# A graph layer with six experts: first graph over two queues in row parts, its norm on VectorE, bias sums in another bank, new orders

## Chip, core and metric

The kernel runs on one core of a Trainium2 chip. The metric is the time of one execution on the device in microseconds (us), as the median of several executions. The engines are TensorE (PE, with its weight loads PEld), VectorE (DVE), ScalarE (ACT), GpSimd (POOL) and SyncE (SP), which here only issues transfers.

## What is computed

There are 8 graphs of 1024 nodes with 128 features each. All arrays are float32. Cut to what matters:

```python
xn = (x - mean(x)) / sqrt(var(x) + 1e-5)              # layer norm over the 128 features
h  = (1 + eps) * xn + adj @ xn                        # adj: 8 x 1024 x 1024
x  = x + relu(h @ W1 + b1) @ W2 + b2                  # 128 -> 256 -> 128
xn = layernorm(x)
p  = softmax(relu(xn @ rw1 + rb1) @ rw2 + rb2)        # 6 experts, the best two are kept
w  = softmax(top two of p)
e_i = relu(relu(xn @ ew1[i] + eb1[i]) @ ew2[i] + eb2[i]) @ ew3[i] + eb3[i]
x  = x + sum over the two of w * e_i
```

## The kernel before

Work is cut into 16 tiles of 512 nodes (t = 0 to 15, two to a graph). For a tile, adj has 512 rows of 1024 columns, 2 MB. It is loaded into `raw` as four column quarters, each into 32 partitions (quarter q into partitions 32q to 32q + 31). GpSimd adds 1 + eps onto the diagonal (`add_diagonal`, two or four instructions a tile), and VectorE transposes blocks of 32 x 32 within partitions (`transpose_adj`, 8 steps m per tile) into a ring of four blocks `adjT`. From tile 2 on, ScalarE rounds each block to a high part (`adj_high`), GpSimd makes the low part (`adj_low`), and TensorE multiplies in three passes (`aggregate`, helper `three_pass`, L996 to L998). Tiles 0 and 1 (`F32_TILES`) skip the split: their blocks are multiplied in full float32 with `xn_first` (L1009), which lies in the output buffer `y`. All eight steps of a tile sum into the bank FA.

After a tile's eighth step come `h_hi` (ScalarE, L831) and `h_lo` (VectorE, L571), the products with W1 in two halves (`gin1`, three passes), `h1` (ScalarE, L839), the product with W2 (`gin2`, L1039), `residual` and `ln2_stats` (VectorE, L588, L595), `moments2`, `offset2`, `norm2` (ScalarE) with `rsqrt2` on GpSimd, the transposition `xn2_transposed` (L1046), `x_hi` and `x_lo`, `router1`, `logits` (L1062), the gates (`less_max`, `top_two`, `gate_parts`, `turn_gates` on VectorE), and for each of six experts `expert1`, `expert_h1` (ScalarE), `h1_low` (GpSimd for even experts, VectorE for odd), `expert2`, `expert_gate` (VectorE, L617) and `expert3` (L1097). Gates go out to memory (`write_gates`, L297) and come back spread over all partitions (`read_gates`, L317); `read_gate_parts` (L306) fetches parts for `expert_biases` (L1106), which adds `c_stack`, the summed bias terms. `c_stack` is made once: `sum_biases` (TensorE, L1114) needs e3 and writes the bank z2[0], `split_bias_terms` (VectorE) takes it, `bias_terms_in_rows` writes z2[1] and `copy_bias_terms` (L694) reads that. expert2 uses z2 too, so `expert2(0, 0)` waits for the copy.

Layer norm of a tile's nodes for aggregation is `ln1_stats` (VectorE), `moments1` (ScalarE), `rsqrt1` (GpSimd), `offset1` and `norm1` (ScalarE, L816).

The order is written out by hand for each engine: a prologue of single steps, then a loop over i in which the steps of tiles i - 1 to i + 5 are interleaved. A step called out of its range does nothing. Engines wait for each other by semaphores only, and each works strictly in the order written. Transfers are issued by SyncE in its own order, and some at the start by ScalarE before its first computation. An issue occupies the issuing engine's sequencer, and what stands behind it on that engine waits.

At the start TensorE warms up with `keep_busy(16)` (L1129) after the first x has come. e1 and e2 (the first two expert weights), W1 and rw1 are loaded into `gate_all` and split into high parts by ScalarE (`weight_high`, L906) and low parts by GpSimd (`weight_low`, L465).

Of the kernel before, what the change touches and what calls it, by code (L numbers as in the profile page):

```python
# [11 lines left out]
P = 128  # L12
# [6 lines left out]
def build(nc, x, adj, eps, W1, b1, W2, b2, rw1, rb1, rw2, rb2, ew1, eb1, ew2, eb2, ew3, eb3, out):  # L19
# [22 lines left out]

    ctx = ExitStack()
    with ctx:
# [10 lines left out]
        half_neg = sb("half_neg", [P, HB])  # L55
# [83 lines left out]
        s_raw0 = sem("adj_in_first_half")  # L139
# [80 lines left out]

        class Steps:
# [17 lines left out]
        def load_first_adj(queue, quarters, m_half):  # L239

            n = QC // 2
            src = adj[0, 0:TN, :].rearrange("(k i) (q a c) -> q a i k c", i=32, q=Q, a=2)
            for q in quarters:
                dst = raw[32 * q:32 * q + 32, 0, 0:RB * QC].rearrange("p (k a c) -> p a k c", a=2, c=n)
                queue.dma_start(dst[:, m_half], src[q, m_half]).then_inc((s_raw0, s_raw[0])[m_half], 16)
# [13 lines left out]

        BIAS_LOADS, WEIGHT_LOADS = 5, 4  # L260
# [4 lines left out]
        def _(sp):  # L265
            @in_turn
            def load_x_perm(t):
                if t in (2, 3):
                    sp.wait_ge(s_norm1, t - 1)
# [50 lines left out]
            def reload_adj(t):  # L320
                if t >= 2:
                    sp.wait_ge(s_tp, (t - 1) * MB)
                if t == 0:
                    load_first_adj(sp, (2, 3), 0)
                    load_x_perm(1)
                    load_first_adj(sp, (2, 3), 1)
                else:
                    load_adj(sp, t, range(Q))
# [16 lines left out]
            def load_e1():  # L345
                sp.dma_start(e1_raw, ew1.rearrange("e d h -> d e h")).then_inc(s_wraw[2], 16)

            def load_e2():
                sp.dma_start(e2_raw, ew2.rearrange("e d h -> d e h")).then_inc(s_wraw[3], 16)

# [4 lines left out]
            load_x(0)  # L355
            load_x_perm(0)
            load_e1()
            load_W1()
            load_x_perm(1)
# [9 lines left out]
            load_x_perm(4)  # L369
            load_x(1)  # L370
            load_x(2)
            reload_adj(3)
# [19 lines left out]
        def _(pool):  # L392
# [6 lines left out]
            @in_turn  # L399
            def rsqrt1(t):  # L400
                pool.wait_ge(s_ve1, t + 1)
                nc.gpsimd.tensor_tensor(rstd1[:, t % 2], ve1[:, t % 2], half_neg[:, :], ALU.pow).then_inc(s_rstd1, 1)
# [17 lines left out]
            def add_diagonal(t, i):  # L420
                if t == 0:

                    if i == 0:
                        pool.wait_ge(s_eye, 1)
                    pool.wait_ge((s_raw0, s_raw[0])[i], 16 * Q)
                    for part in range(2):
                        diagonal(0, part, i * HB, i * HB + HB)
                else:
                    pool.wait_ge(s_raw[t % 2], (t // 2 + 1) * (16 * Q))
# [37 lines left out]
            rsqrt1(0)  # L467
            add_diagonal(0, 0)
            rsqrt1(1)
            weight_low(0)  # L470
            add_diagonal(0, 1)
            add_b2(0)
            add_diagonal(1, 0)
            add_diagonal(1, 1)
            weight_low(1)
            rsqrt1(2)
            weight_low(2)
            rsqrt2(0)
# [755 lines left out]
```

## Time and profile before

| | us |
|---|---|
| median of 3 runs | 453.21 |
| lowest, highest | 453.16, 455.53 |
| the profiled execution | 453.85 |
| its span, first to last instruction | 452.1 |
| TensorE busy | 424.0 |
| VectorE busy | 353.0 |
| ScalarE busy | 328.7 |
| GpSimd busy | 302.9 |

All durations in the argument are from the one profiled execution. A matmul's recorded duration overlaps the next one's, so the distance between starts is what one costs. A 128x128 float32 matmul has two records. In a timeline row "x16" means 16 records merged, with the time from the first start to the last end. "idle before" is the time for which the engine did nothing before a row, and the arrow names what ended it. "SPq" and "ACTq" are the sequencers that issue transfers. In windows PEclk is the granted clock as a share of 2.4 GHz.

### The profile page before, as it was taken

The page shows a single profiled execution, that of the slowest core. Times are in us where ns is not written, and L with a number is a line of the kernel's source. Part 1 is how long each engine was busy: PE and PEld are TensorE (multiplying, and loading weights), DVE is VectorE, ACT ScalarE, POOL GpSimd, SP SyncE. Part 2 cuts the span into 40 slices and gives each one's busy share as a digit, 9 for nine tenths or more (in the row PEclk, how much of TensorE's full clock was granted, in tenths as well). Part 3 has the DMA queues.
Part 4 walks back from the last instruction along what each step waited for, and adds up shares of the span by engine and source line. Part 5 has one row for each costly group of instructions (what it writes and reads, how often), then busy time and mean ns, then how long its engine had stood idle before and what let it go on. Part 6 is the DMA issues. An engine that isn't in the chain of part 4 may idle for free.

```text
span 452.1 us, 7902 instructions
## 1 busy us (share of the span) xinstructions
PE 424.0 (94%) x2414; PEld 355.2 (79%) x2414; DVE 353.0 (78%) x1017; ACT 328.7 (73%) x771; POOL 302.9 (67%) x267
## 2 busy tenths in 40 slices
PE   3488978999999999999999999999999999999996
PEld 3234657788888888888888888888888888887886
DVE  2357987989699897979798897979798895656843
ACT  1429877698878879798878779788878786566541
POOL 0417985988777886878787887878887865512221
PEclk9689899999999999999999999999999999999999
DMA  8999949968485867769684867769595123232261
GB/s 196 223 221 225 218 102 229 215 203 180 129 207 129 228 128 228 141 203 197 184 188 111 236 131 229 136 209 191 191 197 169 40 65 129 59 113 65 106 197 48
DMA packets 78054, 74.55 MB, mean 165 GB/s; under 512 B 9352, under 2 KB 71580, under 8 KB 78012
## 3 DMA queue, kind: packets, MB, share of 16 engines
q1 hardware_dynamic: 75282, 72.73, 65.5%
q10 hardware_dynamic: 2730, 1.32, 1.3%
q8 instruction: 19, 0.31, 0.3%
q14 instruction: 23, 0.19, 0.1%
HBM read 69.25 MB, written 4.78 MB: 164 GB/s over the span
## 4 chain that ended last, share of the span: by engine, by line
PE 71%; DMA 8%; DVE 7%; SPq 7%; issue 2%; POOL 2%; ACT 2%; ACTq 0%; POOLq 0%
PE bank L996 15%; PE bank L1097 14%; PE bank L997 14%; PE bank L998 14%; PE bank L1039 6%; DMA raw<-adj 5%; PE bank L1009 4%; DMA gate_all<-gate_rows 3%; SPq L297 3%; PE bank L1062 2%; SPq L250 2%; PE bank L1106 2%; PE bank L1046 1%; DVE h2e L617 1%; DVE weighed L664 1%
## 5 line engine op out<-in xcount | busy, mean ns | idle before, releaser
L441 POOL TENSOR_TENSOR adj_lo<-adjT,adj_hi 128x512 fp32r<-128x512 f32 x112 | 144.6, 1295 | 23.7 <-ACT adj_hi L788 23.7
L448 POOL TENSOR_TENSOR h1e_lo<-h1e,h1e_hi 128x512 fp32r<-128x512 f32 x48 | 62.8, 1309 | 65.4 <-ACT h1e L899 65.3
L617 DVE SCALAR_TENSOR_TENSOR h2e<-bank,neg_eb,gate_all 128x512 f32<-128x512 f32 x96 | 70.0, 729 | 34.6 <-DMA gate_all<-gate_rows 24.3
L553 DVE STREAM_TRANSPOSE adjT<-raw 128x512 f32<-128x512 f32 x128 | 86.7, 692 | 10.9 <-POOL raw L417 5.9
L1097 PEld LDWEIGHTS bank<-e_sb,h2e 128*128 128x128 f32 x768 | 92.1, 192 | 3.0
L1097 PE MATMUL bank<-e_sb,h2e 128*128 128x128 f32 x768 | 93.7, 275 | 0.0
L898 ACT ACTIVATE h1e_hi<-bank,bias_cols 128x512 fp32r<-128x512 f32 x96 | 65.7, 684 | 37.2 <-PE bank L998 37.0
L788 ACT ACTIVATE adj_hi<-adjT 128x512 fp32r<-128x512 f32 x112 | 68.2, 625 | 1.7 <-DVE adjT L553 1.7
L899 ACT ACTIVATE h1e<-bank,bias_cols 128x512 f32<-128x512 f32 x96 | 65.3, 680 | 0.0
L996 PE MATMUL bank<-adj_hi,xn_lo 128*128 128x512 f32 x112 | 46.9, 419 | 1.3 <-POOL adj_lo L441 1.2
L607 DVE TENSOR_TENSOR h1e_lo<-h1e,h1e_hi 128x512 fp32r<-128x512 f32 x48 | 39.5, 823 | 6.9 <-ACT h1e L899 6.5
L998 PE MATMUL bank<-adj_hi,xn_hi 128*128 128x512 f32 x112 | 44.2, 394 | 0.0
L997 PE MATMUL bank<-adj_lo,xn_hi 128*128 128x512 f32 x112 | 44.1, 394 | 0.0
L996 PE MATMUL bank<-h1e_hi,e_lo 128*128 128x512 f32 x96 | 40.0, 416 | 2.7 <-DVE c_stack L694 1.0
L996 PE MATMUL bank<-xT_hi,e_lo 128*128 128x512 f32 x96 | 40.1, 418 | 0.4 <-ACT h1e L899 0.4
L997 PE MATMUL bank<-xT_lo,e_hi 128*128 128x512 f32 x96 | 38.2, 398 | 0.0
L997 PE MATMUL bank<-h1e_lo,e_hi 128*128 128x512 f32 x96 | 37.9, 395 | 0.0
L998 PE MATMUL bank<-h1e_hi,e_hi 128*128 128x512 f32 x96 | 37.8, 394 | 0.0
L998 PE MATMUL bank<-xT_hi,e_hi 128*128 128x512 f32 x96 | 37.7, 393 | 0.0
L417 POOL TENSOR_TENSOR raw<-raw,eps_eye 128x256 f32<-128x256 f32 (+1 forms) x34 | 24.2, 715 | 17.9 <-DMA raw<-adj 17.9
L1039 PEld LDWEIGHTS bank<-W_sb,h1T 128*128 128x128 f32 x256 | 30.9, 192 | 2.8 <-issue 1.3
L1039 PE MATMUL bank<-W_sb,h1T 128*128 128x128 f32 x256 | 31.3, 276 | 0.9 <-ACT h1T L839 0.9
(116 smaller groups left out, 794.6 us busy)
## 6 DMA issues: line engine op xcount, KB each, us to landing
raw<-adj SPq DMA_DIRECT2D x60, 512.0 KB, 9.4
gate_all<-gate_rows SPq DMA_DIRECT2D x48, 512.0 KB, 5.2
x<-x SPq DMA_DIRECT2D x16, 256.0 KB, 3.1
y_out<-y SPq DMA_DIRECT2D x16, 256.0 KB, 2.4
x_perm<-x SPq DMA_DIRECT2D x60, 64.0 KB, 2.1
raw<-adj ACTq DMA_DIRECT2D x4, 256.0 KB, 7.5
raw<-adj SPq DMA_DIRECT2D x4, 256.0 KB, 7.9
gate_rows<-gatesT SPq DMA_DIRECT2D x64, 9.0 KB
```

The lines of the kernel that those rows point to most:

```text
L441: nc.gpsimd.tensor_tensor(adj_lo[:, n % SLOTS, :], adjT[:, n % RING, :], adj_hi[:, n % SLOTS, :].bitcast(F32), ALU.subtract).then_inc(s_ad ...
L448: nc.gpsimd.tensor_tensor(h1e_lo[:, e % 2, :], h1e[:, e % 2, :], h1e_hi[:, e % 2, :].bitcast(F32), ALU.subtract).then_inc(s_h1lo["pool"], 1)
L553: v_.transpose(adjT[:, n % RING, :].rearrange("p (k i) -> p k i", i=32), src).then_inc(s_tp, 1)
L617: v_.scalar_tensor_tensor(out=h2e[:, e % 2, :], in0=z2[e % 2][:, :], scalar=neg_eb2[:, e:e + 1], in1=gate_all[:, t % 2, e, :], op0=ALU.max ...
L788: nc.scalar.activation(adj_hi[:, n % SLOTS, :], adjT[:, n % RING, :], copy).then_inc(s_adjhi, 1)
L898: nc.scalar.activation(h1e_hi[:, e % 2, :], z1[e % 2][:, :], ACT.Relu, bias=eb1_col[:, e:e + 1])
L899: nc.scalar.activation(h1e[:, e % 2, :], z1[e % 2][:, :], ACT.Relu, bias=eb1_col[:, e:e + 1]) \
L996: mm(dst, w_lo, m_hi, start=start, stop=False)
L997: mm(dst, w_hi, m_lo, start=False, stop=False)
L998: return mm(dst, w_hi, m_hi, start=False, stop=stop)
L1039: last = mm(FC[:, n], h1T[:, c, n], W2_sb[:, c, :], start=(c == 0), stop=(c == NH - 1))
L1097: last = mm(acc[:, n], h2e[:, e % 2, n], e3_sb[:, e, :], start=(e == 0 and k == 0), stop=False, skip_group_check=True)
```

## The change

It has five parts.

- The first graph tiles (t = 0 and 1) are loaded in row parts, four for tile 0 and two for tile 1 (`ROW_PARTS`), quarters 0 and 1 by ScalarE's queue and 2 and 3 by SyncE's (`load_first_rows`). Packets are 1 KB instead of 512 bytes for tile 0. Tile 2 is split over the queues as well (after `s_tp` has reached 8 on ScalarE's). Later tiles stay with SyncE. A step of a first tile now covers `parts` column blocks of one row part, so that its sums go into a part of FA's columns: TensorE issues 4 matmuls of 128 columns (tile 0) or 2 of 256 (tile 1) in place of one of 512.
- The norm of the first graph is made by VectorE (`first_variance`, `norm_first`) with one power instruction on GpSimd (`rsqrt_first`); `moments1`, `offset1`, `norm1`, `rsqrt1` start at tile 2.
- `sum_biases` and `bias_terms_in_rows` write into `acc`, the bank of the third expert layer, and the wait for `c_stack` moves from `expert2(0, 0)` to `expert3(0, 0)`.
- e1 and e2 are loaded by ScalarE's queue; x of tile 0 (`load_x(0)`) moves behind tile 1 of the graph.
- All orders, of prologue and loop, are new on each engine. Warm-up is `keep_busy(18)` and waits for eps instead of x.

```diff
+    ROW_PARTS = (4, 2)
+    DIAGONALS_FIRST = sum(ROW_PARTS)
...
+        def step_of(t, s):
+            parts = ROW_PARTS[t] if t < F32_TILES else 1
+            part, m = divmod(s, MB // parts)
+            return parts, part, m * parts
...
-        def load_first_adj(queue, quarters, m_half):
+        def load_first_rows(queue, t, quarters, part):
+            n = ROW_PARTS[t]
+            rows, size = TN // n, RB // n * QC
+            src = adj[0, t * TN + part * rows:t * TN + (part + 1) * rows, :] \
+                .rearrange("(k i) (q c) -> q i k c", i=32, q=Q)
             for q in quarters:
+                dst = raw[32 * q:32 * q + 32, t, part * size:(part + 1) * size].rearrange("p (k c) -> p k c", c=QC)
+                queue.dma_start(dst, src[q]).then_inc(s_raw_first[t][part], 16)
...
             sp.dma_start(eps_col[:, :], ...).then_inc(s_eps, 16)
-            load_x(0)
             load_x_perm(0)
-            load_e1()
+            load_x_perm(1)
+            reload_adj(0)
             load_W1()
-            load_x_perm(1)
             load_weights()
-            load_e2()
             load_rw1()
-            reload_adj(0)
             reload_adj(1)
             load_x_perm(2)
+            load_x(0)
+            load_e3()
             load_x_perm(3)
             reload_adj(2)
-            load_e3()
...
-            for i in range(0, NT + 3):
+            for i in range(0, NT + 2):
                 reload_adj(i + 4)
+                read_gate_parts(i - 1)
                 write_gates(i)
-                store_y(i - 3)
-                read_gate_parts(i - 1)
                 load_x_perm(i + 5)
                 read_gates(i, 0)
                 read_gates(i, 1)
+                store_y(i - 2)
                 read_gates(i, 2)
                 load_x(i + 3)
...
 # GpSimd
-            rsqrt1(0)
             add_diagonal(0, 0)
-            rsqrt1(1)
-            weight_low(0)
+            rsqrt_first()
             add_diagonal(0, 1)
+            add_diagonal(1, 0)
+            weight_low(0)
             add_b2(0)
...
             for i in range(0, NT):
                 adj_low(i + 2, 6)
-                rsqrt2(i + 1)
                 adj_low(i + 2, 7)
+                h1_low(i, 0)
                 adj_low(i + 3, 0)
...
                 adj_low(i + 3, 5)
                 h1_low(i, 4)
+                xn_low(i + 4)
+                rsqrt2(i + 2)
...
 # VectorE
+            def norm_first():
+                dve.wait_ge(s_rstd_first, 1)
+                for m in range(MB):
+                    h, k = divmod(m, HB)
+                    one = v_.tensor_scalar(xn_first[:, m, :], x_perm[:, m, :], mv1[:, h, k, 0:1], rstd1[:, h, k:k + 1],
+                                           ALU.subtract, ALU.mult)
...
             transpose_adj(0, 7)
+            transpose_adj(1, 0)
+            transpose_adj(1, 1)
             h_lo(0)
+            transpose_adj(1, 2)
+            transpose_adj(1, 3)
             ln1_stats(2)
-            transpose_adj(1, 0)
-            ln1_stats(3)
             residual(0)
             ln2_stats(0)
...
 # ScalarE
-            load_x_quarters(act, 0, (0, 1))
-            load_first_adj(act, (0, 1), 0)
-            load_x_quarters(act, 1, (0, 1))
-            load_first_adj(act, (0, 1), 1)
+            for t in range(F32_TILES):
+                load_x_quarters(act, t, (0, 1))
+            for part in range(ROW_PARTS[0]):
+                load_first_rows(act, 0, (0, 1), part)
             load_biases(act)
+            for part in range(ROW_PARTS[1]):
+                load_first_rows(act, 1, (0, 1), part)
+            load_e1(act)
+            load_e2(act)
+            act.wait_ge(s_tp, MB)
+            load_adj(act, 2, (0, 1))
             weight_high(0)
-            moments1(0)
-            offset1(0)
-            norm1(0)
-            weight_high(1)
-            moments1(1)
-            offset1(1)
-            norm1(1)
-            weight_high(2)
             h_hi(0)
             h1(0, 0)
             h1(0, 1)
             moments1(2)
+            weight_high(1)
+            weight_high(2)
             weight_high(3)
             offset1(2)
+            moments2(0)
             norm1(2)
-            moments2(0)
+            offset2(0)
             xn_high(2)
             moments1(3)
-            offset2(0)
             norm2(0)
...
 # TensorE
-                    mm(FA[:, :], xn_first[:, m, :], adjT[:, n % RING, :], start=(m == 0),
-                       stop=(m == MB - 1)).then_inc(s_agg, 1)
+                    w = TN // parts
+                    for i in range(parts):
+                        last = mm(FA[:, part * w:(part + 1) * w], xn_first[:, m + i, :],
+                                  adjT[:, n % RING, i * w:(i + 1) * w], start=(m + i == 0), stop=(m + i == MB - 1))
+                    last.then_inc(s_agg, 1)
...
-            pe.wait_ge(s_xp[0], 16 * Q)
-            keep_busy(16)
+            pe.wait_ge(s_eps, 16)
+            keep_busy(18)
...
             aggregate(1, 1)
+            sum_biases()
             aggregate(1, 2)
...
+            aggregate(1, 7)
+            xn2_transposed(0)
+            bias_terms_in_rows()
             router1(0)
-            aggregate(1, 7)
             expert1(0, 0)
+            logits(0)
             expert1(0, 1)
-            logits(0)
-            sum_biases()
+            aggregate(2, 0)
             gin1(1, 0)
-            aggregate(2, 0)
+            expert2(0, 0)
```

## Rows read from the trace of the kernel before

**Rows 1.** The page, part 1: busy us, share of the span, instructions

```profile
PE 424.0 (94%) x2414; PEld 355.2 (79%) x2414; DVE 353.0 (78%) x1017; ACT 328.7 (73%) x771; POOL 302.9 (67%) x267
```

**Rows 2.** Windows, middle of the span: busy us per engine, clock, DMA share, GB/s

```profile
160.00:378.00 218.00, 217.82 (x1285) 188.25 (x1284) 188.84 (x512) 178.25 (x415) 171.90 (x146) 1.00 0.65 168
```

**Rows 3.** Timeline of TensorE to 50 us: start, us, line, idle before and releaser

```profile
7.20 6.14 PE L1129 MATMUL bank<-ident 128*128 128x128 f32 x32 [7.20 <-DMA x_perm<-x]
20.08 9.91 PE L1009 MATMUL bank<-adjT,y 128*128 128x512 f32 x16 [6.74 <-DVE adjT L553]
...
31.50 0.47 PE L996 MATMUL bank<-hT_hi,W_lo 128*128 128x512 f32 x1 [1.33 <-DVE hT_lo L571]
...
33.99 2.02 PE L1039 MATMUL bank<-W_sb,h1T 128*128 128x128 f32 x16 [0.87 <-ACT h1T L839]
...
45.58 0.79 PE L996 MATMUL bank<-xT_hi,e_lo 128*128 128x512 f32 x1
...
48.19 1.48 PE L1114 MATMUL bank<-bias_cols,e_sb 128*128 128x1 f32 x12
```

**Rows 4.** TensorE's waits, whole span: total us, times, longest us

```profile
PE bank L1009 <- DVE adjT L553: 8.6, 2, 6.7
...
PE bank L996 <- DVE xT_lo L581: 1.1, 1, 1.1
PE bank L996 <- DVE c_stack L694: 1.0, 1, 1.0
PE bank L996 <- DVE h1e_lo L607: 1.0, 1, 1.0
```

**Rows 5.** Windows of the start, columns as in rows 2

```profile
4.00:12.00 8.00, 4.80 (x22) 4.83 (x23) 1.69 (x10) 1.98 (x4) 0.51 (x1) 1.00 1.15 266
20.00:24.00 4.00, 3.92 (x5) 1.85 (x6) 2.55 (x5) 3.23 (x9) 2.93 (x5) 0.50 1.11 212
25.00:25.50 0.50, 0.50 (x2) 0.16 (x1) 0.00 (x0) 0.00 (x0) 0.00 (x0) 0.50 1.10 244
...
26.00:28.00 2.00, 2.00 (x6) 0.92 (x5) 1.00 (x2) 0.00 (x0) 0.00 (x0) 1.00 1.11 205
```

**Rows 6.** Transfers up to 19.1 us by queue: packets, MB, share

```profile
q1 hardware_dynamic: 5541, 2.64, 70.7%
q10 hardware_dynamic: 2730, 1.32, 30.7%
```

**Rows 7.** Timeline of all engines to 42 us, columns as in rows 3

```profile
7.46 1.28 ACT L906 ACT_TABLE_LOAD   x1 [7.46 <-issue]
...
10.81 0.42 ACT L906 ACTIVATE W_hi<-gate_all 128x256 fp32r<-128x256 f32 x1 [2.06 <-DMA gate_all<-L_gnn_W]
...
14.53 4.55 SPq L237 DMA_DIRECT2D raw<-adj  x4
...
20.14 0.73 POOL L465 TENSOR_TENSOR W_lo<-gate_all,W_hi 128x256 fp32r<-128x256 f32 x1
...
30.03 0.60 ACT L831 ACTIVATE hT_hi<-bank 128x512 fp32r<-128x512 f32 x1 [6.50 <-PE bank L1009]
...
30.66 0.69 DVE L571 TENSOR_TENSOR hT_lo<-bank,hT_hi 128x512 fp32r<-128x512 f32 x1 [3.35 <-ACT hT_hi L831]
...
31.44 1.20 SPq L352 DMA_DIRECT2D e_sb<-L_ffn_expert_w  x1
...
36.77 0.87 DVE L595 BATCH_NORM_STATS2 bn<-x 128x6 f32<-128x128 f32 x4
...
40.46 1.65 ACT L866 ACTIVATE xn<-x,off,rstd 128x128 f32<-128x128 f32 x4
```

**Rows 8.** The page, part 5: the transposes of a graph block, count, busy, mean ns

```profile
L553 DVE STREAM_TRANSPOSE adjT<-raw 128x512 f32<-128x512 f32 x128 | 86.7, 692 | 10.9 <-POOL raw L417 5.9
```

**Rows 9.** Timeline of GpSimd, steady state, columns as in rows 3

```profile
208.84 1.02 POOL L435 TENSOR_TENSOR rstd<-ve,half_neg 128x4 f32<-128x4 f32 x1
```

**Rows 10.** Timeline of TensorE, steady state and end, columns as in rows 3

```profile
212.87 0.39 PE L996 MATMUL bank<-adj_hi,xn_lo 128*128 128x512 f32 x1
...
438.63 0.50 PE L996 MATMUL bank<-h1e_hi,e_lo 128*128 128x512 f32 x1 [0.50 <-DVE h2e L617]
```

More of the change, by code:

```diff
@@ L138, in build @@
         s_eye = sem("eps_eye_ready")
-        s_raw0 = sem("adj_in_first_half")
+        s_raw_first = [[sem(f"adj_in_{t}_rows_{r}") for r in range(n)] for t, n in enumerate(ROW_PARTS)]
+        s_ve_first = sem("first_variances_ready")
+        s_rstd_first = sem("first_rstd_ready")
+        s_norm_first = sem("first_x_normed")
         s_raw = [sem("adj_in_even"), sem("adj_in_odd")]
@@ L424, in add_diagonal @@
                         pool.wait_ge(s_eye, 1)
-                    pool.wait_ge((s_raw0, s_raw[0])[i], 16 * Q)
-                    for part in range(2):
-                        diagonal(0, part, i * HB, i * HB + HB)
+                    for part in ((0,), (1, 2, 3))[i]:
+                        pool.wait_ge(s_raw_first[0][part], 16 * Q)
+                        diagonal(0, part // 2, part % 2 * HB, part % 2 * HB + HB)
+                elif t == 1:
+                    pool.wait_ge(s_raw_first[1][i], 16 * Q)
+                    diagonal(1, i, 0, MB)
                 else:
-                    pool.wait_ge(s_raw[t % 2], (t // 2 + 1) * (16 * Q))
+                    pool.wait_ge(s_raw[t % 2], t // 2 * (16 * Q))
                     diagonal(t, i, 0, MB)
@@ L685, in split_bias_terms @@
                 steps = Steps(dve, s_c, 0)
-                steps.then(TT(cT[:, :], z2[0][:, 0:E], eb3_col, ALU.add))
+                steps.then(TT(cT[:, :], acc[:, P:P + E], eb3_col, ALU.add))
                 steps.then(v_.tensor_copy(cT_hi[:, :], cT[:, :]))
@@ L726, in _ @@
             transpose_adj(1, 7)
+            split_bias_terms()
             x_lo(0)
@@ L776, in _ @@
                 ln2_stats(i + 2)
+                expert_gate(i, 2)
+                gate_parts(i + 1)
+                turn_gates(i + 1)
+                expert_gate(i, 3)
+                h1_low(i, 5)
         @block.scalar
@@ L967, in _ @@
                 expert_h1(i, 0)
-                adj_high(i + 3, 1)
+                adj_high(i + 3, 0)
                 x_hi(i + 1)
                 h_hi(i + 2)
+                adj_high(i + 3, 1)
+                expert_h1(i, 1)
+                moments1(i + 4)
+                router_hidden(i + 1)
                 adj_high(i + 3, 2)
-                expert_h1(i, 1)
-                router_hidden(i + 1)
                 adj_high(i + 3, 3)
                 offset1(i + 4)
+                adj_high(i + 3, 4)
                 expert_h1(i, 2)
-                adj_high(i + 3, 4)
+                exp_logits(i + 1)
+                norm1(i + 4)
+                h1(i + 2, 0)
+                h1(i + 2, 1)
                 adj_high(i + 3, 5)
-                norm1(i + 4)
-                exp_logits(i + 1)
-                h1(i + 2, 0)
-                xn_high(i + 4)
-                h1(i + 2, 1)
                 expert_h1(i, 3)
@@ L986, in _ @@
                 adj_high(i + 3, 6)
-                moments1(i + 5)
+                exp_difference(i + 1)
+                xn_high(i + 4)
                 adj_high(i + 3, 7)
-                exp_difference(i + 1)
         @block.tensor
@@ L1113, in sum_biases @@
                 for e in range(E):
-                    last = mm(z2[0][:, e:e + 1], e3_sb[:, e, :], eb2_col[:, e:e + 1], start=True, stop=True)
+                    last = mm(acc[:, P + e:P + e + 1], e3_sb[:, e, :], eb2_col[:, e:e + 1], start=True, stop=True)
                 last.then_inc(s_setup_pe, 1)
```

247 lines of the change are left out of this document (124 added, 123 removed).

## Prediction

> **What bounds the kernel now.** I read busy times first, then windows, then TensorE's timeline, then who released it. TensorE is busy for 424.0 of 452.1 us [rows 1]. From 160 to 378 us it is busy 217.82 of 218 us at the full clock, while VectorE has 188.8, ScalarE 178.3 and GpSimd 171.9 us of work [rows 2]. There a reorder can gain nearly nothing. It can only open a gap. So the gain must come from the two ends.
>
> The start is long. TensorE's first useful matmul comes at 20.08 us, after 6.74 us in which it waited for a block of the first graph; the 6.14 us of matmuls before are warm-up. The first 8 blocks end at 30.0, the first projection (gin1) begins at 31.50, gin2 ends at 33.99 + 2.02 = 36.0, and the first expert matmul starts at 45.58 [rows 3]. That last start is my mark: up to it I follow the new order step by step. Before it TensorE waits 8.6 us in two pieces for transposed blocks, after it 1.0 us for c_stack (the bias sums) and 1.0 us for h1e_lo [rows 4].
>
> **What the transfers allow.** Between 20 and 24 us only SyncE's queue carries the graph, at 212 GB/s, and later at 205. From 4 to 12 us, where both queues carry data, it is 266. At 25.0 us the load passes from quarter 1 (partitions 32 to 63) to quarter 2 (64 to 95): the half microsecond in which packets of both are under way shows 244, and then it is 205 again [rows 5]. So both halves at once move more than one half. In the new start ScalarE's queue loads quarters 0 and 1 and SyncE's 2 and 3, together. The trace has no such stretch over whole graphs. I bound the rate by 205 and 285 GB/s (266 and some for longer packets; an estimate) and take 260, near the 266 row and above the short 244.
>
> The Trainium skill (SBUF — State Buffer, "Can I just issue two DMAs to hit both halves?") says no: two transfers at once, one from partition 0 and one from 64, gained 6%. By that rule the rate is 218 and the sum below ends at 451 instead of 448. The trace speaks against it with 244 and 266, over short or mixed stretches.
>
> **Part 1, first tile.** By 19.1 us the queues had moved 2.64 + 1.32 = 3.96 MB [rows 6]; taking off 8 us at 266 and 7.1 us at some 220 leaves 0.27 MB by 4 us. So x (0.52 MB), now first, is in at about 4.9 us, and a fourth of graph tile 0 (0.52 MB) every 2.0 us after it: 6.9, 8.9, 10.9 and 13.0. Eight transposes of 0.69 us [rows 8] follow the parts, so the 8 steps end near 17.5 instead of 30.0. A step is now 4 matmuls of 128 columns. 16 records of that width take 2.02 us in gin2 (8 matmuls), so 4 take 0.9 to 1.0, as the 0.86 us of a step of 512 columns: no change. Norms on VectorE (8 instructions, between 0.15 and 0.9 us each if they queue behind GpSimd, an estimate from the spread of small instructions) lie in this slack. Warm-up (18 pairs of matmuls instead of 16) now waits for eps alone and starts some 3 us earlier, beside the transfers, at no cost. All this is 12.5 us early, but it isn't what counts next.
>
> **Part 2, ScalarE's queue of issues decides.** gin1(0) needs W1_hi and hT_hi, both made by ScalarE, and ScalarE now first issues x, tile 0, biases, tile 1, e1, e2 and half of tile 2. A queue doesn't take issues without end: by 19.1 us SyncE had issued 7489 packets (counted from the code up to tile 1) and 5541 had moved, and its four issues of tile 1 took 4.55 us [rows 6, 7]. So about 1,950 may be open. ScalarE has 5141 packets to issue, so 3,190 must have moved before it is free: x, both its halves of tiles 0 and 1, and 0.3 MB of e1, 2.7 MB. With equal shares that is 5.4 MB in all, 4.85 MB after x: 4.9 + 4.85/0.26 = 23.5 us (28.6 at 205, 21.9 at 285). Then its table load 1.28, W1_hi 0.42, hT_hi 0.60, hT_lo 0.69 (W1_lo, 0.73 on GpSimd, beside them) [rows 7]: gin1 starts at 26.6 instead of 31.5, 4.9 us earlier. The h_lo on VectorE now stands behind two transposes of tile 1, whose first half needs 4.4 MB: 19.9 us, plus diagonal and transposes, 22. W1_lo stands behind the first diagonal of tile 1 on GpSimd in the same way, 20.6 + 0.73. Both are hidden by ScalarE; without that cover gin1 would start at 24. SyncE drops e1, e2 and the first x2 from before the graph, which is why its halves keep pace.
>
> **Part 3, the clock.** Now TensorE idles from about 17.5 to 26.6. It idled from 13.3 to 20.1 before, and then ran at half clock (0.50, 1.2 GHz) until 25.7, full from 26 on [rows 5]. So gin1 (1.4 us) and 0.8 us of gin2 double: 2.2 us lost. It can be none if the clock stays, so 0 to 2.2; I take 2.2 as the same gap is in the rows. gin2 ends at 26.6 + (36.0 - 31.5) + 2.2 = 33.3, 2.7 us early.
>
> **Part 4, to the mark.** TensorE then has tile 1's 8 steps (8 x 0.86) and the moved bias sums (1.5), 8.4 us: 41.7. Bias sums need e3, in SyncE's queue after 3.6 MB: 7.2 MB in all, 30.6 us, in time (at 205 it is 37.5 and stops TensorE for 2 us). The other chain: residual 0.69, statistics 0.87 + 0.38, moments 0.5, then on ScalarE norm1(2) 1.65 (as L866 [rows 7]), offset2 0.85, xn_high 0.6, moments1(3) 0.5, norm2(0) 1.65 = 7.7 us to 41.0. So it is TensorE. Transposition 0.4, xT_hi 0.6, xT_lo 0.7 with hand-offs 0.2, router 0.7: the first expert matmul at 44.3, 1.3 us early, but with the bias sums (1.5, at 48.19 before [rows 3]) done: 2.8 us gained.
>
> **Part 5, after the mark.** expert2(0,0) no longer waits for c_stack: 1.0 us. It asks it of expert3(0,0), far behind. h1_low(0,1) on VectorE moves ahead of the gates: up to 1.0 us; I take 0.9 [rows 4], as the expert's activations on ScalarE still come first. Weights' low parts, adj_low and xn_low are the same instructions and move with the rest.
>
> **Part 6, the end.** gates of the last tile: SyncE now reads them before storing y and before the gate parts, 1.2 us of issues less on the chain, which ends the 0.50 us wait at 438.63 [rows 10] with its refill: 0.7 us. logits come one expert3 earlier too, which then adds nothing.
>
> **Sum.** 2.8 + 1.0 + 0.9 + 0.7 = 5.4 us. The profiled execution took 453.85 us (span 452.1 and 1.75 around it), 0.64 over the median of 453.21. So 453.85 - 5.4 = 448.45 profiled, **447.8 us** as a median.
>
> **Rivals.**
> *Faster still.* 285 GB/s frees ScalarE 1.6 us earlier, the clock stays full (2.2), and the wait for xT_lo (1.1 [rows 4]) goes: 447.8 - 4.9 = 442.9. For it: the waits after the mark stem from a start that the new orders take apart. Against: GpSimd and VectorE have the same work there, and the gap before gin1 is in the sum.
> *One rate.* If two queues move no more than one (205), ScalarE is free 5.1 us later: 447.8 + 5.1 = 452.9, no change that can be told. For it: rows at 212 and 205. Against: 244 and 266.
> *Slower, a gap in each tile.* In steady state GpSimd's rstd2 now stands ahead of adj_low(.., 6). Before, rstd starts at 208.84 and takes 1.02 [rows 9]; so the moved adj_low (1.29) ends at 211.2, and TensorE wants it at 212.87 [rows 10]: 1.7 us of slack. If in the new orders the statistics come over 1.7 us later, every further microsecond is one per tile. At 2.3 us it is 0.6 us for 14 tiles, 8.4: 456.2. Against: VectorE's place for them hardly changes.
> *It doesn't do what it says.* An early tile 0 that waits for ScalarE is in the sum already; it is one-rate's case if that queue is deeper in debt.
>
> **How the numbers follow.** This kernel's measurement tells 0.5% (2.3 us) from no change: below 450.9 is faster, above 455.5 slower. Forecast (444.5 to 450.9) 0.42; faster still 0.28; one rate 0.17; gap 0.10; 0.03 for a gain by causes not named. Faster 0.73, same 0.17, slower 0.10. The range leaves out the gap and the far end of "faster still": 441.5 to 453.0, which takes in the bounds 205 and 285.
>
> **What would show it.** Windows from 5 to 23 us near 260 GB/s (205: one rate). ScalarE's last issue near 23.5, gin1 near 26.6, half clock under it, first expert matmul near 44.3, no wait for c_stack. TensorE full from 160 to 378 us; a wait for adj_lo in each tile would be the gap. If ScalarE's queue takes all issues without waiting, gin1 starts near 20 and I am too careful; if e3 holds TensorE, too bold.

## The result, and the profile after

The changed kernel takes **451.53 us** (median of 20 runs, 449.32 to 454.6) against 454.0 us of the kernel before beside it (20 runs). The ratio is **0.9938, 95% interval 0.9919 to 0.9956**: 2.5 us or so faster, where 5.4 us were forecast. Its profiled execution took 454.07 us (span 452.2), so that profile is 2.5 us above its own median. A second profile of the same kernel, from the first experiment, took 450.64 us (span 448.9). I read both, and take what they share for the kernel's own and what differs for scatter.

The page, part 1, after (answers to [rows 1]), and the windows from 160 to 378 us (to [rows 2]), from 4 to 24 us, and of three stretches of the start. Columns as in [rows 2]:

```profile
PE 429.9 (95%) x2482; PEld 369.1 (82%) x2482; DVE 356.5 (79%) x1026; ACT 320.5 (71%) x751; POOL 304.3 (67%) x266
```

```profile
160.00:378.00 218.00, 218.00 (x1287) 188.66 (x1286) 188.95 (x517) 177.13 (x418) 172.39 (x146) 1.00 0.68 171
...
4.00:24.00 20.00, 14.48 (x101) 14.00 (x101) 12.06 (x37) 2.19 (x3) 4.91 (x7) 0.98 1.07 266
...
24.00:33.00 9.00, 7.81 (x26) 6.51 (x27) 3.50 (x14) 3.43 (x7) 1.97 (x2) 0.50 1.17 251
...
37.00:43.00 6.00, 6.00 (x18) 5.10 (x19) 3.44 (x13) 3.31 (x12) 4.14 (x5) 0.50 0.81 154
67.50:74.00 6.50, 5.28 (x15) 3.24 (x13) 2.65 (x5) 4.73 (x12) 4.03 (x4) 0.50 1.06 229
```

The steady part is full, as before. The transfers run at 266 GB/s, near the 260 assumed. But half clock (0.50) comes three times in the start. The kernel before had it under its first sums and once more, from 49.6 to 53 us by the granted clock of its trace.

TensorE's timeline after (answers to [rows 3]):

```profile
12.06 7.54 PE L1051 MATMUL bank<-adjT,y 128*128 128x128 f32 x64 [1.30 <-DVE y L601]
...
24.32 0.77 PE L1035 MATMUL bank<-hT_hi,W_lo 128*128 128x512 f32 x1 [4.54 <-DVE hT_lo L609]
...
28.09 3.75 PE L1082 MATMUL bank<-W_sb,h1T 128*128 128x128 f32 x16 [0.87 <-ACT h1T L878]
31.63 2.76 PE L1051 MATMUL bank<-adjT,y 128*128 128x256 f32 x8
36.21 2.21 PE L1159 MATMUL bank<-bias_cols,e_sb 128*128 128x1 f32 x12 [1.81 <-DMA e_sb<-L_ffn_expert_w]
38.28 8.06 PE L1051 MATMUL bank<-adjT,y 128*128 128x256 f32 x24
...
49.05 0.40 PE L1035 MATMUL bank<-xT_hi,e_lo 128*128 128x512 f32 x1
...
65.70 0.47 PE L1035 MATMUL bank<-adj_hi,xn_lo 128*128 128x512 f32 x1 [2.04 <-POOL adj_lo L460]
```

The first 8 steps end 10 us sooner and gin1 starts 7.2 us sooner (31.50 before). Then it is given back: gin2 at half clock, a wait for e3 before the bias sums, 6 steps of tile 1 in 8.06 us that take 5.43 at full clock. The mark, the first expert matmul, is at 49.05 instead of 45.58. The second profile of the same kernel, same view:

```profile
24.68 0.77 PE L1035 MATMUL bank<-hT_hi,W_lo 128*128 128x512 f32 x1 [4.81 <-DVE hT_lo L609]
...
28.45 3.75 PE L1082 MATMUL bank<-W_sb,h1T 128*128 128x128 f32 x16 [0.87 <-ACT h1T L878]
...
36.46 1.50 PE L1159 MATMUL bank<-bias_cols,e_sb 128*128 128x1 f32 x12 [2.33 <-DMA e_sb<-L_ffn_expert_w]
37.82 5.43 PE L1051 MATMUL bank<-adjT,y 128*128 128x256 f32 x24
...
45.96 0.40 PE L1035 MATMUL bank<-xT_hi,e_lo 128*128 128x512 f32 x1
```

Here no half clock falls under tile 1's sums, and the mark is at 45.96. The wait for e3 is in both.

Later markers: the start of gin2 of one tile near 100 us, of the last near 400, and of the last bias matmuls (L1106 before, L1151 after). Before, from its trace:

```profile
102.97 1.95 PE L1039 MATMUL bank<-W_sb,h1T 128*128 128x128 f32 x16
404.61 1.95 PE L1039 MATMUL bank<-W_sb,h1T 128*128 128x128 f32 x16
447.87 0.66 PE L1106 MATMUL bank<-c_stack,gT_stack 32*128 32x128 f32 x4
```

The second profile of the changed kernel:

```profile
100.90 1.95 PE L1082 MATMUL bank<-W_sb,h1T 128*128 128x128 f32 x16
401.88 1.95 PE L1082 MATMUL bank<-W_sb,h1T 128*128 128x128 f32 x16
...
444.65 0.66 PE L1151 MATMUL bank<-c_stack,gT_stack 32*128 32x128 f32 x4
```

In the first profile they are at 104.38, 405.36 and 448.05. That gives a budget, in us, plus is gained (sums before rounding):

| stretch | forecast | profile 1 | profile 2 |
|---|---|---|---|
| up to the mark | +1.3 | -3.5 | -0.4 |
| mark to gin2 near 100 | +3.4 (bias sums 1.5 moved away, 1.9) | +2.1 | +2.5 |
| 12 tiles between the two gin2 | 0 | +0.7 | +0.7 |
| last gin2 to last bias matmuls | +0.7 | +0.6 | +0.5 |
| sum | +5.4 | -0.2 | +3.2 |

### The profile page after: what moved, and what is told of

Read it like the earlier page. It is cut to its first block, busy times and chain, and to the rows that moved or that the text cites. A ratio compares the mean times of both kernels' runs of the same rounds, so it can differ in the third digit from the quotient of the medians.

```text
span 452.2 us, 8031 instructions
## 1 busy us (share of the span) xinstructions
PE 429.9 (95%) x2482; PEld 369.1 (82%) x2482; DVE 356.5 (79%) x1026; ACT 320.5 (71%) x751; POOL 304.3 (67%) x266
## 4 chain that ended last, share of the span: by engine, by line
PE 85%; DMA 4%; POOL 4%; SPq 3%; ACT 2%; issue 1%; DVE 0%; ACTq 0%
PE bank L1142 19%; PE bank L1035 18%; PE bank L1037 17%; PE bank L1036 17%; PE bank L1082 6%; DMA e_sb<-L_ffn_expert_w 4%; PE bank L1105 3%; PE bank L1151 2%; PE bank L1051 2%; POOL adj_lo L460 2%; PE bank L1089 2%; SPq L258 1%; SPq L263 1%; POOL h1e_lo L467 1%; PE bank L1159 0%
## 5 line engine op out<-in xcount | busy, mean ns | idle before, releaser
L1142 PE MATMUL bank<-e_sb,h2e 128*128 128x128 f32 x768 | 99.4, 276 | 0.0
L1142 PEld LDWEIGHTS bank<-e_sb,h2e 128*128 128x128 f32 x768 | 94.4, 192 | 3.1
L575 DVE STREAM_TRANSPOSE adjT<-raw 128x512 f32<-128x512 f32 x112 | 73.7, 685 | 3.3 <-POOL adj_lo L460 3.3
L645 DVE TENSOR_TENSOR h1e_lo<-h1e,h1e_hi 128x512 fp32r<-128x512 f32 x48 | 41.7, 868 | 7.3 <-ACT h1e L938 7.2
L1035 PE MATMUL bank<-xT_hi,e_lo 128*128 128x512 f32 x96 | 38.7, 404 | 0.7 <-ACT h1e L938 0.7
L1035 PE MATMUL bank<-h1e_hi,e_lo 128*128 128x512 f32 x96 | 38.4, 400 | 0.1
L1082 PEld LDWEIGHTS bank<-W_sb,h1T 128*128 128x128 f32 x256 | 32.6, 200 | 2.8 <-issue 1.6
L1082 PE MATMUL bank<-W_sb,h1T 128*128 128x128 f32 x256 | 32.9, 284 | 0.9 <-ACT h1T L878 0.9
```

The lines of the kernel that those rows point to most:

```text
L575: v_.transpose(dst.rearrange("p (k i) -> p k i", i=32), src[:, m]).then_inc(s_tp, 1)
L1035: mm(dst, w_lo, m_hi, start=start, stop=False)
L1082: last = mm(FC[:, n], h1T[:, c, n], W2_sb[:, c, :], start=(c == 0), stop=(c == NH - 1))
L1142: last = mm(acc[:, n], h2e[:, e % 2, n], e3_sb[:, e, :], start=(e == 0 and k == 0), stop=False, skip_group_check=True)
```

## The experiments

The ratio is always to the kernel before, run beside it on the same chip. It comes from the single executions, so it can differ a little from the quotient of the medians. "The mark" is the start of the first expert matmul in the run's one profile.

**The same again, and the two halves of the change.** The first run is the changed kernel as it is. The second has the new start with the old steady loops, the third the reverse (on every engine, only the bodies of the loops over tiles are exchanged).

> The changed kernel as it is, beside the others of this batch. Both theories: its ratio to the kernel before stays near 0.994 (449.5 to 453.5 us), and which of these values comes out depends on how long the clock is at half under tile 1's sums (36 to 44 us) and around 70 us.

> The changed kernel with the loop orders of the kernel before on all five engines; the new start and its prologue orders stay. Theory one (the start gained little, since TensorE stood again for e3, at half clock and for the turned x2; the loop's order gained some 2.4 us between 80 and 400 us): 453 to 454.5 us, as slow as before. Theory two (the start gives all of the gain, the loop none): 451 to 452 us, as the changed kernel.

> The kernel before with the changed kernel's loop orders on all five engines; old start, old prologue. Theory one: 451 to 452 us, all of the gain. Theory two: 454 us, none of it, or slower if the new orders open gaps of up to 2 us where GpSimd makes the low parts (64 to 76 us).

Measured: again 451.85 us, 0.9946 [0.9917, 0.9976]; new start alone 454.71, 0.9993 [0.9961, 1.0025]; new loops alone 454.17, 0.9994 [0.9965, 1.0023]. Neither half shows a gain alone. The two intervals together still allow the gain of the whole, so it isn't shown either that the halves need each other. What is shown: the new start, whose first sums end 10 us sooner, is worth little by itself.

**The idle time before gin1, filled.** 18 pairs of warm-up matmuls between the bias transposition and gin1:

```
             biases_in_columns()
+            keep_busy(18)
             gin1(0, 0)
```

> The changed kernel with 18 warm-up matmuls (results thrown away) between the turned biases and gin1(0), in the gap of 4.5 us. If the idle gap is what the clock falls for: full clock at gin1 and gin2, so gin2 ends near 30 instead of 31.8 and the wait for e3 after it grows by the same 1.8 us: total 0 to 1 us faster. If the start were bound by TensorE's speed alone, as the forecast had it: 2.2 us faster.

Measured 453.82 us, 0.9977 [0.9951, 1.0003]. The half clock under gin1 and gin2 is gone: gin2 takes 2.02 instead of 3.75 us, and the next step starts 2.2 us sooner (29.41). The wait for e3 takes them:

```profile
27.55 2.02 PE L1082 MATMUL bank<-W_sb,h1T 128*128 128x128 f32 x16 [0.87 <-ACT h1T L878]
...
35.83 2.33 PE L1159 MATMUL bank<-bias_cols,e_sb 128*128 128x1 f32 x12 [4.53 <-DMA e_sb<-L_ffn_expert_w]
38.03 7.93 PE L1051 MATMUL bank<-adjT,y 128*128 128x256 f32 x24
```

The wait grew from 1.81 to 4.53 us, and half clock follows it. So the first layer's start and its clock don't set the mark. What lands near 36 us does, with the clock behind it.

**The bias sums put late again.** sum_biases() behind expert1(0,1), bias_terms_in_rows() behind gin1(1,1), split_bias_terms() behind less_max(0), as in the kernel before:

```
             aggregate(1, 1)
-            sum_biases()
...
             expert1(0, 1)
+            sum_biases()
```

> The changed kernel with the bias sums, their split and their transposition put back after expert1(0, 1), less_max(0) and gin1(1, 1), so that TensorE doesn't ask for e3 between two blocks of tile 1. If e3 alone holds the start: 2 to 3 us faster than the changed kernel (449 to 450). If the next late thing is x of tile 3 (it landed at 37.6 us, and VectorE's transposes of tile 1 stand behind its statistics): 0 to 1 us.

Measured 455.43 us, 1.0029 [1.0000, 1.0057]: worse. Its profile is of its slowest execution (459.31 us). No wait for e3, but the next late landing stands right behind it. VectorE waits 3.27 us for x of tile 3 (landed at 37.64), and tile 1's last transposes behind that hold TensorE:

```profile
39.58 5.34 PE L1051 MATMUL bank<-adjT,y 128*128 128x256 f32 x12 [4.02 <-DVE adjT L577]
```

**The norm's turn early.** xn2_transposed(0) ahead of aggregate(1,5), x_lo(0) ahead of split_bias_terms(), bias_terms_in_rows() behind expert1(0,0):

> The changed kernel with xn2_transposed(0) back after aggregate(1, 4) instead of after aggregate(1, 7), x_lo(0) ahead of split_bias_terms and router1(0) ahead of bias_terms_in_rows. If ScalarE's 5.2 us behind x_hi(0) (41.6 to 46.8) is what makes the low parts of tile 2 late: adj_hi of tile 2 comes 3 to 5 us earlier, TensorE's waits for adj_lo (3.4 us) go, 2 to 3 us faster than the changed kernel. If GpSimd's own work is the cause: within 0.5 us.

Measured 452.46 us, 0.9949 [0.9925, 0.9974]: no different from the changed kernel. Its mark is 47.8, its wait for e3 4.16 us.

**ScalarE freed.** Its issues of e1, e2 and its half of tile 2 go behind its first compute. In this first version h_lo(0) on VectorE and weight_low(0) on GpSimd also go ahead of tile 1's first transposes and diagonal:

```
-            load_e1(act)
-            load_e2(act)
-            act.wait_ge(s_tp, MB)
-            load_adj(act, 2, (0, 1))
             weight_high(0)
             h_hi(0)
+            load_e1(act)
+            load_e2(act)
             h1(0, 0)
             h1(0, 1)
+            act.wait_ge(s_tp, MB)
+            load_adj(act, 2, (0, 1))
...
+            h_lo(0)
             transpose_adj(1, 0)
             transpose_adj(1, 1)
-            h_lo(0)
...
+            weight_low(0)
             add_diagonal(1, 0)
-            weight_low(0)
```

> The changed kernel with ScalarE's issues of e1 and e2 moved behind h_hi(0) and that of half of tile 2 behind h1(0, 1); h_lo(0) ahead of the transposes of tile 1, weight_low(0) ahead of its diagonal. The forecast's step (ScalarE's queue decides when gin1 starts): gin1 at 21 us instead of 24.3, at full clock or nearly, and transfers of SyncE's queue (x of tiles 2 and 3, e3) 2 to 4 us earlier, as half of tile 2 no longer shares: 2 to 4 us faster. Rival (what follows is bound by later chains of tile 0 and 1 anyway): within 1 us.

Measured **448.65 us, 0.986 [0.9828, 0.9893]**, faster than both kernels: the forecast's 5.4 us and a little more, by a change of places alone. gin1 starts at 23.19, and the bias sums don't wait. But ScalarE now waits 2.35 and 3.08 us for e1 and e2 ahead of norm2(0), and TensorE for that:

```profile
41.30 1.11 PE L1089 MATMUL bank<-ident,xn 128*128 128x128 f32 x4 [5.01 <-ACT xn L905]
```

**One queue for the graph.** All four quarters of tiles 0 to 2 on SyncE, ScalarE keeping x, biases, e1 and e2:

> The changed kernel with all graph quarters of tiles 0 to 2 on SyncE's queue; ScalarE's carries x, biases, e1 and e2 only. If two queues in both halves of the partitions move more than one: graph tile 0 complete near 16 us instead of 13.4, at 205 to 215 GB/s, and the rows from 8 to 12 us fall from 345 to about 215. If not: the same arrival. Total 0 to 3 us slower, less what ScalarE gains by having little to issue.

Measured 454.22 us, 0.9979 [0.9944, 1.0013]. Its window, and the diagonals of tile 0's last three parts on GpSimd (each released by its transfer):

```profile
4.00:24.00 20.00, 16.69 (x101) 15.85 (x101) 10.17 (x34) 2.30 (x3) 3.43 (x5) 0.91 1.06 232
```

```profile
15.84 0.45 POOL L433 TENSOR_TENSOR raw<-raw,eps_eye 128x128 f32<-128x128 f32 x1 [3.85 <-DMA raw<-adj]
17.97 0.46 POOL L433 TENSOR_TENSOR raw<-raw,eps_eye 128x128 f32<-128x128 f32 x1 [1.68 <-DMA raw<-adj]
19.93 0.45 POOL L433 TENSOR_TENSOR raw<-raw,eps_eye 128x128 f32<-128x128 f32 x1 [1.50 <-DMA raw<-adj]
```

The changed kernel has 266 GB/s in the same window, and the last of these at 13.40:

```profile
13.40 0.46 POOL L433 TENSOR_TENSOR raw<-raw,eps_eye 128x128 f32<-128x128 f32 x1 [1.48 <-DMA raw<-adj]
```

With the graph in two queues 15% more was moved, and tile 0 was in 6.5 us sooner. ScalarE's queue still carries x, e1 and e2 in the run with one (0.84 of 4.63 MB in the window), so 232 isn't one queue alone, and their share is in the 6.5 us. The rates speak against the rival "one rate".

**The edits of the good version, apart.** First the issues alone, without the two orders on VectorE and GpSimd. Then both, with moments2(0), offset2(0), norm2(0) ahead of weight_high(2) and (3). Then the same with e1 and e2 issued ahead of h_hi(0):

> The changed kernel with one edit: ScalarE issues e1, e2 and its half of tile 2 behind its first compute (weight_high(0), h_hi(0); the tile's half behind h1(0,1)). The orders on VectorE and GpSimd are those of the changed kernel (h_lo(0) behind the transposes (1,0) and (1,1), weight_low(0) behind add_diagonal(1,0)). The version with both edits measured 0.986 of the time of before. Theory one (the held ScalarE is nearly all of it): ACT_TABLE_LOAD again near 11, hT_hi near 21.7, gin1 at most 1 us later than with both edits (24.2), ratio 0.986 to 0.989. Theory two (the orders on the two other engines are half of it): gin1 near 24.3 as in the changed kernel, because VectorE's two transposes and GpSimd's diagonal stand in the way, ratio 0.990 to 0.995.

> The best version so far (issues behind the first compute, h_lo(0) and weight_low(0) early; 448.65, ratio 0.986) with moments2(0), offset2(0) and norm2(0) ahead of weight_high(2) and weight_high(3) on ScalarE, which there wait 2.35 and 3.08 us for e1 and e2. Theory one (what stands in ScalarE's order sets when the first expert starts): TensorE's 5.01 us wait before the first turn of the norm, at 41.30, goes, the turn starts at about 36.5 and the first expert matmul at about 41 instead of 45.3; of these 4 us half to all stays: ratio 0.977 to 0.983. Theory two (e1's low part, made from a transfer that lands at 30.8 and by a GpSimd that works after 38, is next, and then the low parts of tile 2): the turn is early, the wait moves to weight_low(2) or to adj_lo, and the time stays at 0.984 to 0.988.

> As the run with the early norm, but ScalarE also issues e1 and e2 before h_hi(0), between 15.4 and 21.7, where it waits for the last sum of tile 0 anyway. Theory one (the landing of e1 and e2, 30.8 and 34.7, is late): they land about 5 us sooner, weight_high(2) and (3) don't wait, expert work starts up to 2 us sooner than without this edit, ratio 0.975 to 0.980. Theory two (bandwidth is shared: 12 us of transfers at about 250 GB/s stay what they are): what e1 and e2 gain, the second half of tile 1 and its sums lose, and the ratio is that of the run with the early norm or up to 0.004 above it.

Measured: issues alone 448.73 us, **0.9873 [0.9853, 0.9893]**; early norm 448.28, 0.9865 [0.9845, 0.9886]; issues earlier still 452.07, 0.9936 [0.9913, 0.996]. In the first of them:

```profile
25.39 0.47 PE L1035 MATMUL bank<-hT_hi,W_lo 128*128 128x512 f32 x1 [3.35 <-DVE hT_lo L609]
...
34.29 1.40 PE L1159 MATMUL bank<-bias_cols,e_sb 128*128 128x1 f32 x12
```

gin1 is 1 us later than in the changed kernel, and yet the whole gain is there. So the held ScalarE wasn't the cost. What differs at the bias sums is e3: issued at nearly the same time, it takes 10.1 us to land. Who waited for it, in the changed kernel and in this one, with time from issue to landing:

```profile
L364 SPq DMA_DIRECT2D e_sb<-L_ffn_expert_w x1: 2762/2762/2762, 16.9 to 16.9; - x1
...
  PE bank L1159: 1.8, 1
...
DMA to landing us min/median/max: 19.2/19.2/19.2
```

```profile
L364 SPq DMA_DIRECT2D e_sb<-L_ffn_expert_w x1: 2347/2347/2347, 17.3 to 17.3; - x1
...
DMA to landing us min/median/max: 10.1/10.1/10.1
```

The earlier issue of e1 and e2 shows the same from the other side. gin1 starts at 21.10, sooner than in any other run, and TensorE then stops for e3, with half clock behind:

```profile
35.16 2.72 PE L1159 MATMUL bank<-bias_cols,e_sb 128*128 128x1 f32 x12 [7.82 <-DMA e_sb<-L_ffn_expert_w]
37.73 7.31 PE L1051 MATMUL bank<-adjT,y 128*128 128x256 f32 x24
```

**The good version with the old loops.**

> The best version so far (448.65, ratio 0.986) with the five steady loops of the kernel before. The new loops alone gave 0.9994 and the new start alone 0.9993, both together 0.994 to 0.995. Theory one (the new loops take 2 us off the steady tiles whatever the start; with the old start a slower one hid it): 450.8 to 452, ratio 0.991 to 0.994. Theory two (the orders of loop and start fit each other, and the gain of the loops is in the first tile, where the old loop waits on work that the new start has put elsewhere): 452 or above, ratio 0.995 or more. Theory three (the loops are worth nothing, the start's timing is all): 448 to 450, ratio 0.986 to 0.989.

Measured 449.73 us, 0.9887 [0.9863, 0.9911]. With the landings in order the new start alone gives 5 us; the loops add about 1 (0.986 against 0.9887, whose intervals overlap).

**Which transfers stand in the way.** The changed kernel with one group moved each: ScalarE's half of tile 2 alone behind h1(0,1); e1 and e2 alone behind h_hi(0); e3 alone ahead of x_perm(2) and x(0) on SyncE:

```
             reload_adj(1)
+            load_e3()
             load_x_perm(2)
             load_x(0)
-            load_e3()
```

> The changed kernel with ScalarE's half of tile 2 alone issued behind h1(0,1) (in the changed kernel at 16.81, in 4.37 us, which hold ScalarE until 21.2); e1 and e2 are still issued at 11 to 12.7. Moving all three measured 0.9873 against 0.9938 to 0.9946 for the changed kernel. Theory one (a held ScalarE): ScalarE makes W_hi near 15 and isn't held, so this run has the whole gain, 0.986 to 0.989. Theory two (e3's landing: what ScalarE's queue has open when SyncE issues e3 at 16.9 shares the transfers with it): 1 MB of the 1.75 MB is out of the way, e3 lands near 30 instead of 36.2 (26 to 27 with all three moved), and the ratio is 0.988 to 0.991, with hT_hi at the end of tile 0's sums in any case.

> The changed kernel with e1 and e2 alone issued behind h_hi(0) on ScalarE; its half of tile 2 stays ahead of weight_high(0). Theory one (a held ScalarE): the tile's half is issued with 0.75 MB less ahead of it and holds ScalarE less or not at all, gin1 at 24 or sooner, ratio 0.986 to 0.989. Theory two (e3's landing): the 1 MB of tile 2 is in e3's way, the 0.75 MB of e1 and e2 are not: e3 lands near 32, a wait of 0 to 3 us is left, ratio 0.989 to 0.993; and e1 and e2, now behind the tile's half, land near 33 and 37, late for norm2(0).

> The changed kernel with SyncE issuing e3 right behind tile 1's parts (at about 13.8) instead of behind x_perm(2) and x(0) (at 16.9); ScalarE as in the changed kernel, held until 21. Theory two (e3's landing is what costs): it lands 3 to 6 us sooner than 36.2, the bias sums don't wait (1.8 us in the changed kernel), and there is a ratio of 0.989 to 0.992. Theory one (a held ScalarE): 0.993 to 0.996, as without the edit, or worse if x_perm(2) and x(0) come late.

Measured: tile 2's half late **448.21 us, 0.9875 [0.9853, 0.9898]**; e1 and e2 late 454.69, 1.0007 [0.998, 1.0033]; e3 first 452.4, 0.9966 [0.9941, 0.9991]. The whole gain hangs on ScalarE's half of tile 2, 1 MB that GpSimd asks for at 38.4 us at the soonest and TensorE's first step of tile 2 at 45. Moving it alone lets e3 land in 13.7 us. With it left in front, the other two moves only exchange one late landing for another. In the second run e1 lands at 33.8 and e2 at 39.2, norm2(0) stands behind both on ScalarE, and TensorE waits 4.31 us for it. In the third x comes late. VectorE waits 6.45 us for that of tile 2, which lands at 32.3 instead of 28.1, and GpSimd gets that of tile 0 at 35.56 instead of 31.03; tile 1's first rows are on time (20.43, 21.53 in the changed kernel). VectorE's wait, and TensorE's behind it:

```profile
32.31 0.87 DVE L585 BATCH_NORM_STATS2 bn<-x_perm 128x6 f32<-128x128 f32 x4 [6.45 <-DMA x_perm<-x]
```

```profile
39.59 5.20 PE L1051 MATMUL bank<-adjT,y 128*128 128x256 f32 x16 [2.57 <-DVE adjT L577]
```

e3 isn't the only landing that tile 2's half holds up. VectorE takes the statistics of tile 3's x ahead of tile 1's last three transposes. In the changed kernel it waits for that x, in the run with the half late it doesn't:

```profile
37.62 0.87 DVE L585 BATCH_NORM_STATS2 bn<-x_perm 128x6 f32<-128x128 f32 x4 [2.62 <-DMA x_perm<-x]
```

```profile
33.05 0.83 DVE L585 BATCH_NORM_STATS2 bn<-x_perm 128x6 f32<-128x128 f32 x4
```

The run with e1 and e2 late also settles what a free ScalarE is worth. It makes hT_hi at 20.05 there, VectorE gets to hT_lo at 23.81, behind two transposes of tile 1:

```profile
20.05 0.60 ACT L870 ACTIVATE hT_hi<-bank 128x512 fp32r<-128x512 f32 x1 [0.23 <-PE bank L1051]
```

```profile
22.58 1.30 DVE L577 STREAM_TRANSPOSE adjT<-raw 128x512 f32<-128x512 f32 x2 [5.39 <-POOL raw L433]
23.81 0.65 DVE L609 TENSOR_TENSOR hT_lo<-bank,hT_hi 128x512 fp32r<-128x512 f32 x1
```

In the changed kernel ScalarE ended hT_hi at 23.41 and VectorE those transposes at about 23.5: two causes 0.1 us apart, so removing one is worth nothing.

**All of it together.**

> All three issues of ScalarE behind its first compute, e3 first on SyncE, and moments2(0), offset2(0), norm2(0) ahead of weight_high(2) and weight_high(3). The first of them alone measured 0.9873 (448.73), with h_lo(0) and weight_low(0) early 0.986, with the early norm too 0.9865: three versions within 0.5 us whose first expert matmul came at 43.7, 45.3 and 41.5. If something behind the start sets the end (GpSimd's adj_lo of tile 2 at about 60, with the half clock behind it), this one too measures 0.985 to 0.988; if the start counts one for one, 0.981 to 0.984.

Measured 451.85 us, 0.9946 [0.9926, 0.9966], outside both expectations. VectorE's and GpSimd's orders are those of the changed kernel here, not those of the run with the early norm. So h_lo(0) stands behind two transposes of tile 1: TensorE waits 4.66 us for hT_lo, with half clock under gin1 and gin2. It waits 3.49 us for xT_lo, as in the run with the early norm (3.04). Tile 1's first rows came no later than in the good versions (21.35 us, 21.91 with tile 2's half late, 22.60 with the issues alone). Why this run loses what those gain isn't shown.

Across the kernels with the new loops, the four with the mark at 45.33 or sooner measured 0.986 to 0.9875, all others, with marks from 46 to 50, 0.9936 or more. Within the four there is no order (marks 41.45, 41.51, 43.69, 45.33). What evens them out stands between the mark and gin2 near 100 us: from that gin2 to the end of the execution 13 of their 14 profiles take 349.6 to 350.0 us (the filled gap 350.6). With the issues alone that stretch is 55.1 us, with tile 2's half late 60.8. In the latter tile 2 itself is late: GpSimd waits 3.01 us for it, until 41.40, TensorE then for adj_lo, and the clock is at half for 17.0 us in two stretches after the mark (6.8 with the issues alone). ScalarE's late issue, and TensorE's wait:

```profile
27.64 0.91 ACTq L249 DMA_DIRECT2D raw<-adj  x2
```

```profile
47.20 0.76 PE L1035 MATMUL bank<-adj_hi,xn_lo 128*128 128x512 f32 x1 [2.88 <-POOL adj_lo L460]
```

That profile took 451.95 us, 3.7 above the run's median, so how much of this the median holds isn't shown.

## Why the prediction missed

The sign was right, the size was not: 451.53 us lies in the range, 3.7 us above the forecast, less than half of the gain.

*Part 1, transfers and first tile:* the transfers were right, the 8 steps 2 us off. 266 GB/s from 4 to 24 us (260 assumed); last part of tile 0 at 13.40 (13.0); the 8 steps end at 19.5 (17.5), since they start at 12.06, behind the norm, and go on at 0.94 us each. What set them late is norm_first, priced as hidden: TensorE waits 1.30 us for it. The Trainium skill (SBUF — State Buffer, "Can I just issue two DMAs to hit both halves?") gives 6% for two transfers at once; by it the sum ended at 451, close to what came, but for another reason. Here the measurement decides: 266 against 232 GB/s is 15%, with whole quarters in both queues and four of them.

*Part 2, ScalarE's queue decides:* the hold is there, but it decides nothing. Two rows of ScalarE after:

```profile
16.81 4.37 ACTq L249 DMA_DIRECT2D raw<-adj  x2
21.21 1.28 ACT L945 ACT_TABLE_LOAD   x1 [21.21 <-issue]
```

ScalarE was free at 21.21 (forecast 23.5) and gin1 began at 24.32 (26.6). Of ScalarE's packets 3329 had moved by then (3190 forecast): the count was nearly right, and it came 2.3 us sooner. "Without that cover gin1 would start at 24" is what the run with e1 and e2 late shows (24.61). Neither a free ScalarE nor a gin1 at 21.1 was worth anything.

*Part 3, the clock:* half clock came under gin1 and gin2 in both profiles, and cost 3.0 us, not 2.2: gin1 to gin2's start takes 3.77 instead of 2.49, gin2 3.75 instead of 2.02. I had it end within gin2.

*Part 4, to the mark: the step that failed.* From tile 1's first step to the turn of the norm I summed 8.4 us, with e3 in time. It took 14.6 us in one profile (31.63 to 46.18) and 11.1 in the other (32.00 to 43.08); from there to the mark 2.9 (2.6). I put e3's landing at 30.6, "in time", from 7.2 MB in all, half of them SyncE's. Queues, MB and share, up to 30.6 us in the changed kernel (q10 is ScalarE's, q1 SyncE's), then up to 27.4 us, where e3 has landed, in the run with ScalarE's issues moved:

```profile
q10 hardware_dynamic: 5175, 3.91, 54.6%
q1 hardware_dynamic: 5247, 3.45, 45.1%
```

```profile
q1 hardware_dynamic: 5634, 3.64, 54.3%
q10 hardware_dynamic: 3879, 2.89, 42.2%
```

The sum was right (7.38 MB) and e3's place in its queue too (3.64 MB). Three things were missing. The shares weren't equal: ScalarE's queue, with tile 2's half in it, had taken 3.91 MB and SyncE's was 0.15 short, about 1.2 us at half of 251 GB/s. A transfer arrives in 16 parts, which the trace marks one by one: 14 of e3's between 32.4 and 33.7 us, the last two at 34.7 and 36.2. The latest part sets the wait, 2.5 us after the bulk. With tile 2's half moved they arrive from 27.6 to 31.0, with all three issues moved from 25.5 to 27.4. The Trainium skill (DMA: Bandwidth & Descriptors, "Issuing engines are not separate DMA queues") says that transfers of several issuing engines interleave on the same DMA engines. The trace agrees: 19.2 us against 10.1 for the same 384 KB. TensorE's wait of 1.8 to 2.3 us is the "2 us" that I gave to the bound of 205 GB/s. And x of tile 3, whose landing stood in no step, was late too: VectorE waited 2.62 us for it, until 37.62 (2.94, until 38.44, in the second profile). The sums of tile 1 then ran at half clock in one of the two profiles, 8.06 us instead of 5.43, which I had not priced either. Mark: 45.96 and 49.05, forecast 44.3. Moving tile 2's half helps by 3 us and takes both waits away. How the 3 us divide between e3, x of tile 3 and the clock isn't shown: e3 put first gave nothing, as x of tiles 2 and 0 then came late.

*Part 5, after the mark:* the waits for c_stack and for h1e_lo are gone, but from the mark to gin2 near 100 us 2.1 to 2.5 us were gained, of 3.4: with the bias sums' 1.5 taken off, 0.6 to 1.0 instead of 1.9. Against it stand TensorE's waits for adj_lo from 45 to 105 us, 3.4 and 2.6 us in the two profiles instead of 1.2, the longest 2.0 at 65.70, with half clock from 67.5. That they are all of the rest isn't shown.

*Part 6, the end:* near. 0.5 to 0.6 us (0.7), and the wait of 0.50 us is gone. The steady tiles gave 0.7 us that I had at nothing.

*The rivals.* "One rate" fell by its cause (15% between the graph in one queue and in two), though its 452.9 is nearer than my forecast. "Faster still" needed 442.9; the best kernel of this study reaches 448.2. The gap in each tile isn't there: 218.00 of 218 us busy.

## What to carry to other kernels

Price the landing of each transfer, not its queue's length: here what another engine had issued before shared the rate. A 1 MB transfer that no engine asked for in the next 25 us, issued because its queue was free, cost 3 us here: issued 11 us later, with no other edit, it took the kernel from 0.994 to 0.9875. When one wait seems to decide, look for what stands a microsecond or two behind it: taking away one alone (idle time, e3's wait, the hold of ScalarE) gained nothing in four of the runs (the gap filled, the bias sums late, e1 and e2 late, e3 first).

## What I had not expected

The same binary shows other half-clock stretches from execution to execution: tile 1's 6 steps took 8.06 us in one profile and 5.43 in the next, behind waits of 1.81 and 2.33 us for e3, and the profiled times were 454.07 and 450.64. The Trainium skill (TensorE: Matmul & The Clock Gate, "What's actually happening") says that the count of slow matmuls at one kernel's start differs from run to run. These two profiles show such a difference 37 us in, not at the first matmuls. For this kernel a budget from one profile is good to 2 or 3 us, not to 1: the run with tile 2's half late was profiled at 451.95 us, with a median of 448.21.

Starting TensorE's first layer sooner didn't pay where the data behind it wasn't there: gin1 began at 25.39 in a run of 0.9873 and at 21.10 in one of 0.9936.
